# Weighing both halves of a selective-scan state on VectorE, with GpSimd left to make the drives

**Trace summary.** The page is one execution under the profiler, slowest core; times in us unless marked ns, Lnnn a source line. Parts: engine busy times, 40 slices in busy tenths (PEclk is TensorE's granted clock), DMA queues, the critical chain, the costliest instruction groups (busy, mean ns, idle before and its releaser), DMA issues.

```text
span 205.3 us, 1960 instructions
## 1 busy us (share of the span) xinstructions
PE 154.6 (75%) x596; PEld 81.9 (40%) x596; DVE 167.4 (82%) x254; ACT 87.3 (43%) x139; POOL 137.1 (67%) x98
## 2 busy tenths in 40 slices
PE   8879930199668890948186986999788949998954
PEld 8745730144222430314032632244333425696543
DVE  0757399999994889999997895999999972858783
ACT  2396932036278573333142524645573230035401
POOL 6422729678997993999699879999999550300040
PEclk9999995569999999699958998899999988889999
DMA  6610079810280163055009006505000000000011
GB/s 205 252 13 0 16 220 426 300 77 0 93 316 0 29 235 161 0 203 209 0 14 391 5 0 201 207 0 191 13 0 3 0 0 2 0 3 0 0 51 51
DMA packets 5499, 19.96 MB, mean 97 GB/s; under 512 B 671, under 2 KB 2721, under 8 KB 3570
## 3 DMA queue, kind: packets, MB, share of 16 engines
q1 hardware_dynamic: 5106, 18.63, 24.7%
q10 hardware_dynamic: 288, 1.15, 1.6%
q0 software_dynamic: 96, 0.07, 0.3%
HBM read 19.19 MB, written 0.66 MB: 97 GB/s over the span
## 4 chain that ended last, share of the span: by engine, by line
DVE 35%; issue 26%; PE 14%; POOL 11%; DMA 6%; ACT 5%; DVEq 1%; SPq 0%; POOLq 0%
DVE state L724 15%; POOL drive L337 6%; DVE hc L734 5%; PE y_ps L1025 4%; DMA ssm_sb<-in_pack_ssm_dram 3%; POOL hc L347 3%; DVE bc_parts L686 3%; DVE u L670 3%; ACT sel L512 2%; PE w L989 2%; PE y_ps L1019 2%; DMA b_bc<-bc_rows_dram 2%; DVE drive L714 2%; PE c_ps L1009 1%; ACT k_big L562 1%
## 5 line engine op out<-in xcount | busy, mean ns | idle before, releaser
L337 POOL TENSOR_TENSOR drive<-dtu,b_bc 128x1024 f32<-128x1024 f32 x31 | 73.8, 2384 | 13.0 <-DVE state L724 12.6
L724 DVE TENSOR_TENSOR_SCAN state<-decay,drive 128x512 f32<-128x512 f32 x64 | 74.5, 1203 | 6.3 <-ACT decay L506 6.0
L506 ACT ACTIVATE decay<-dt,a_neg 128x496 f32<-128x496 f32 x64 | 42.7, 675 | 62.1 <-DVE state L724 59.9
L1025 PE MATMUL y_ps<-hc,ssm_sb 128*128 128x512 f32 x124 | 65.7, 654 | 0.9 <-POOL hc L347 0.8
L1009 PE MATMUL c_ps<-bc_parts,sel 96*128 96x512 bf16 x32 | 13.4, 419 | 38.8 <-DVE hc L734 26.2
L347 POOL TENSOR_TENSOR hc<-state,c_bc 128x512 f32<-128x512 f32 x31 | 39.6, 1277 | 0.0
L1025 PEld LDWEIGHTS y_ps<-hc,ssm_sb 128*128 128x128 f32 x124 | 24.8, 208 | 27.4 <-issue 21.8
L324 POOL TENSOR_TENSOR ln_rstd<-ln_var,half_neg 128x4 f32<-128x4 f32 x6 | 6.2, 1028 | 37.3 <-DVE ln_var L640 37.3
L1009 PEld LDWEIGHTS c_ps<-bc_parts,sel 96*128 96x128 bf16 x32 | 3.2, 100 | 57.6 <-DVE hc L734 42.0
L734 DVE TENSOR_TENSOR hc<-state,c_ps 128x512 f32<-128x512 f32 x33 | 21.8, 662 | 1.4 <-PE c_ps L1009 1.3
L670 DVE SCALAR_TENSOR_TENSOR u<-w,ssm_sb,u 128x496 f32<-128x496 f32 (+2 forms) x12 | 8.0, 710 | 3.1 <-ACT u L445 3.0
(11 more groups left out here) (185 smaller groups left out, 223.4 us busy)
## 6 DMA issues: line engine op xcount, KB each, us to landing
c_bc<-bc_rows_dram SPq DMA_DIRECT2D x8, 1024.0 KB, 4.7
b_bc<-bc_rows_dram SPq DMA_DIRECT2D x7, 1024.0 KB, 4.8
att_sb<-in_pack_att_dram ACTq DMA_DIRECT2D x1, 707.0 KB, 6.7
ssm_sb<-in_pack_ssm_dram SPq DMA_DIRECT2D x1, 646.0 KB, 7.2
x_sb<-in_x_dram SPq DMA_DIRECT2D x2, 256.0 KB, 5.8
b_bc<-bc_rows_dram SPq DMA_DIRECT2D x2, 256.0 KB, 3.8
b_bc<-bc_rows_dram SPq DMA_DIRECT2D x1, 512.0 KB, 5.1
ada_sb<-in_pack_ada_dram ACTq DMA_DIRECT2D x1, 418.5 KB, 3.6
```

Of the source, the lines that this page charges most:

```text
L337: tt(drive[:, i % RD, :, :], dtu[c][:, :, :], b_bc[:, i // GROUP % RG, i % GROUP, :].unsqueeze(1).broadcast_to([P, HALVES, CT]), ALU.mult)\
L506: A(batches(decay[h][:, :])[:, :, 1:S], batches(dt[c][:, h, :])[:, :, 1:S], ACT.Exp, scale=a_neg[:, h * N + n:h * N + n + 1]).then_inc(s[" ...
L724: V.tensor_tensor_scan(state[:, i % RH, h, :], decay[h][:, :], drive[:, i % RD, h, :], 0.0, ALU.mult, ALU.add)\
L1025: last = mm(y_ps[h][:, :], ident, hc[:, i % RC, h, :], start=False, stop=(n == N - 1))
```

**Old kernel.**

| | before |
|---|---|
| time, median of 2 runs | 207.69 us (206.47 to 208.9) |
| the profiled execution's own time | 207.13 us |
| its span in the trace | 205.3 us |
| VectorE (DVE) busy | 167.4 us, 82% |
| GpSimd (POOL) busy | 137.1 us, 67% |
| TensorE (PE) busy | 154.6 us, 75% |
| ScalarE (ACT) busy | 87.3 us, 43% |
| chain that ended last, by engine | DVE 35%, issue 26%, PE 14%, POOL 11%, DMA 6%, ACT 5% |
| TensorE's mean granted clock | 0.916 of full speed |

**Task.**

```python
def step(h, inp):
    dt_t, B_t, C_t, u_t = inp
    dA = jnp.exp(dt_t[:, :, None] * A)
    h = h * dA + (dt_t * u_t)[:, :, None] * B_t[:, None, :]
    y = jnp.einsum('bdn,bn->bd', h, C_t)
    return (h, y)
...
_, ys = jax.lax.scan(step, h0, seq)
y = jnp.transpose(ys, (1, 0, 2)) + u * D_param
```

**Change tried.** VectorE now weighs both halves of a step in one operation of 128 x 1024 elements, which reads the C row in PSUM twice; only the very last step is weighed half by half, as before. GpSimd's `weigh_side` is gone, and so are the buffer `c_bc` and the eight DMA loads that filled it; only the N rows of B are copied to DRAM, instead of the 2N rows of B and C. The waits on `hc_side` become waits on `hc_ready`.

```diff
-        bc_rows = shared("bc_rows", [BCR, CT])
+        bc_rows = shared("bc_rows", [N, CT])
...
-        c_bc = sb("c_bc", [P, RG, GROUP, CT])
...
-            def spread_c(k):
-
-                c, n = k * GROUP // N, k * GROUP % N
-                if k >= RG:
-                    sync.wait_ge(s["hc_side"], GROUP * (k - RG + 1))
-                sync.dma_start(c_bc[:, k % RG, :, :], bc_dram[c][N + n:N + n + GROUP, :].partition_broadcast(P))\
-                    .then_inc(c_in[k], 16)
...
-            def weigh_side(i):
-
-                gp.wait_ge(c_in[i // GROUP], 16)
-                gp.wait_ge(s["scan_done"], HALVES * (i + 1))
-                if i >= RC:
-                    gp.wait_ge(s["y_mm"], i - RC + 1)
-                tt(hc[:, i % RC, 1, :], state[:, i % RH, 1, :], c_bc[:, i // GROUP % RG, i % GROUP, :], ALU.mult)\
-                    .then_inc(s["hc_side"], 1)
...
                 if i + LEAD < CHUNKS * N:
                     drive_step(i + LEAD)
-                if i > 0:
-                    weigh_side(i - 1)
...
-                A(bc_rows[c][:, :], bc_banks[c][0:BCR, :], ACT.Copy).then_inc(s["rows_ready"], 1)
+                A(bc_rows[c][:, :], bc_banks[c][0:N, :], ACT.Copy).then_inc(s["rows_ready"], 1)
...
                 if i >= RH:
-                    dve.wait_ge(s["hc_side"] if h else s["hc_ready"], i - RH + 1)
+                    dve.wait_ge(s["hc_ready"], i - RH + 1)
...
-            def weigh(i, halves=(0,)):
+            def weigh(i):
 
                 dve.wait_ge(s["c_mm"], i + 1)
                 if i >= RC:
                     dve.wait_ge(s["y_mm"], i - RC + 1)
-                for h in halves:
-                    dve.wait_ge(s["scan_done"], HALVES * i + h + 1)
-                    V.tensor_tensor(hc[:, i % RC, h, :], state[:, i % RH, h, :], c_ps[:, :], ALU.mult)\
-                        .then_inc(s["hc_ready"], 1)
+                dve.wait_ge(s["scan_done"], HALVES * (i + 1))
+                V.tensor_tensor(hc[:, i % RC, :, :], state[:, i % RH, :, :],
+                                c_ps[:, :].unsqueeze(1).broadcast_to([P, HALVES, CT]), ALU.mult).then_inc(s["hc_ready"], 1)
...
-            weigh(CHUNKS * N - 1, range(HALVES))
+            for h in range(HALVES):
+                weigh_half(CHUNKS * N - 1, h)
...
-                    pe.wait_ge(s["hc_side"] if h else s["hc_ready"], i + 1)
+                    pe.wait_ge(s["hc_ready"], i + 1)
```

More of the change, by code:

```diff
@@ L179, in mamba_attention_kernel @@
         hc = sb("hc", [P, RC, HALVES, CT])
-        bc_dram = [nc.dram_tensor(f"bc_rows_dram{c}", [BCR, CT], fp32) for c in range(CHUNKS)]
+        bc_dram = [nc.dram_tensor(f"bc_rows_dram{c}", [N, CT], fp32) for c in range(CHUNKS)]
         warm_in = sb("warm_in", [P, P])
@@ L215, in mamba_attention_kernel @@
         b_in = [sem(f"b_in{k}") for k in range(len(B_LOADS))]
-        c_in = [sem(f"c_in{k}") for k in range(CHUNKS * N // GROUP)]
         bc_out = [sem(f"bc_out{c}") for c in range(CHUNKS)]
@@ L221, in mamba_attention_kernel @@
             bc_mm rows_ready bc_top bc_rest_ready bc_mid bc_ready dtr_mm dtr_ready dt_mm sp_abs sp_exp_ready sp_ready dt_ready
-            dtu_ready drive_ready drive_first hc_side decay_zeroed decay_ready scan_done c_mm hc_ready y_mm
+            dtu_ready drive_ready drive_first decay_zeroed decay_ready scan_done c_mm hc_ready y_mm
             g_ready proj_mm gated_ready x1_ready x1b_ready stat1 aggr1 var1 away1 rstd1 shift1 hat1 hat1_T x1n_ready
@@ L290, in _ @@
                 spread_b(k)
-            spread_c(0)
             spread_b(3)
-            spread_c(1)
             for k in (2, 3):
                 spread_b(k + 2)
-                spread_c(k)
             rows_out(1)
@@ L731, in weigh, with weigh_half @@
                     dve.wait_ge(s["y_mm"], i - RC + 1)
-                for h in halves:
-                    dve.wait_ge(s["scan_done"], HALVES * i + h + 1)
-                    V.tensor_tensor(hc[:, i % RC, h, :], state[:, i % RH, h, :], c_ps[:, :], ALU.mult)\
-                        .then_inc(s["hc_ready"], 1)
+                dve.wait_ge(s["scan_done"], HALVES * (i + 1))
+                V.tensor_tensor(hc[:, i % RC, :, :], state[:, i % RH, :, :],
+                                c_ps[:, :].unsqueeze(1).broadcast_to([P, HALVES, CT]), ALU.mult).then_inc(s["hc_ready"], 1)
+            def weigh_half(i, h):
+                dve.wait_ge(s["c_mm"], i + 1)
+                dve.wait_ge(s["y_mm"], i - RC + 1)
+                dve.wait_ge(s["scan_done"], HALVES * i + h + 1)
+                V.tensor_tensor(hc[:, i % RC, h, :], state[:, i % RH, h, :], c_ps[:, :], ALU.mult)\
+                    .then_inc(s["hc_ready"], 1)
             def gate_z(c):
```

**After the run.** Slower: a run takes 2.5% more time than it did.

| | before | after |
|---|---|---|
| time, median (runs) | 207.34 us (10) | 213.33 us (11) |
| lowest to highest | 206.47 to 212.16 | 211.01 to 215.99 |
| ratio after/before, 95% interval | | 1.0249 [1.0197, 1.0302] |
| span of the profiled execution | 205.3 us | 210.9 us |
| VectorE busy | 167.4 us | 177.8 us |

The kernel became slower by 6.0 us between the medians. The ratio compares only executions in the chip's faster state, while the medians take in all of them, so it is 1.0249 and not 213.33/207.34. That the kernel is slower is clear; whether by more than 2% is not quite settled, as the interval begins at 1.0197.

A forecast was written before the change was run, and what follows sets the result against it. VectorE, busy 126.46 of 137.00 us in the scan stage, was taken to set most of its pace. The terms 207.7 + 18 - 7 - 4 = 214.7 us, with a slightly earlier first load, gave 214 us, range 207.5 to 219.

The forecast's parts named there:

- The step that added 18.0 us for the second half: VectorE, scan stage: 31 weighings grow from 512 to 1024 elements, second half estimated at the same 0.58 us, +18.0 us.
- The step that gave back 7 us of idle time as waits on GpSimd: VectorE's 10.5 us idle in the scan stage: largest pieces read as waits on GpSimd, an estimated 7 us recovered.
- the 2.7 us idle that the prediction read as waits on GpSimd: VectorE idle between 116 and 128 us in the scan stage, 2.7 us, counted among the waits on GpSimd.
- The step that gave back 4 us of held operations: VectorE operations ending just as a GpSimd one does (film constants, casts, dtu): 4 us back, GpSimd idle about a third.
- The step that kept DMA and TensorE off the path: Scan stage: vanishing loads of C hardly on the chain of waits; PE, busy 98 us of 137, stays off the path.
- The step that left the rest alone: The tail after the scans: claimed unchanged, with no time added or removed.
- The earlier first load: Start of the kernel: a slightly earlier first load takes the sum from 214.7 to 214 us.
- The rival, that GpSimd was the real pace and the kernel would end at 207 us,: Scan stage: VectorE's busy time hides waiting; nearly all 10.5 us idle and some 8 us held return; no separate chance given.

**Why the prediction was right, and which of its steps were not.**

The forecast was 214 us, slower, in a range from 207.5 to 219; the measured median is 213.33 against 207.34, 6.0 us slower, with a ratio of 1.0249 (95% interval 1.0197 to 1.0302).

**The main cause.** The change moves work to VectorE, which already set the pace of the scan stage (from the first scan to the last weighing, 31 to 167 us in the kernel before). VectorE was busy 92% of that stage before and 96% after. Weighing both halves holds it 1.11 us in each of 31 steps where half 0 alone held it 0.58: 16.4 us more. That this is what costs was shown directly: with half 1 left out of VectorE's operation, and no other engine's work altered, the changed kernel took 200.19 us, 13.1 us less. With the wide operation split in two narrow ones it took 215.33 us, so it is not the joining that costs, but VectorE's time.

**The step that added 18.0 us for the second half** was right in kind and 1.6 us too large. It took the second half at the full 0.58 us of a separate operation; in one operation of 1024 elements it costs 0.53.

**The step that gave back 7 us of idle time as waits on GpSimd** failed in both size and cause. The idle time fell by 4.2 us, from 9.9 to 5.7. And for the largest wait it was not GpSimd that had been waited for. The profile named ScalarE's decay as what ended this wait of 2.76 us, and the prediction read a GpSimd drive into it because the one from 62.00 us ended at about the same time, 64.34. That drive is for a scan two steps later. Counting the drives from the first, the scan that waited needs this one, which had landed at 56.77 us:

```profile
54.41 2.36 POOL L337 TENSOR_TENSOR drive<-dtu,b_bc 128x1024 f32<-128x1024 f32 x1 [0.49 <-DVE state L724]
```

ScalarE's timeline of the kernel before shows what the wait was:

```profile
59.04 1.28 ACT L451 ACT_TABLE_LOAD   x1
60.33 1.15 ACT L451 ACTIVATE u<-u 128x512 f32<-128x512 f32 x2
61.39 1.06 ACT L456 ACTIVATE z_s<-w 128x512 f32<-128x512 f32 x2
62.47 1.28 ACT L593 ACT_TABLE_LOAD   x1
63.77 1.27 ACT L506 ACTIVATE decay<-dt,a_neg 128x496 f32<-128x496 f32 x2
```

Two table loads and four activations stand between two pairs of decays, 4.7 us of ScalarE's own work, while VectorE runs dry after its weighing. In the changed kernel the same burst stands there, and the next scan starts at 65.02 instead of 64.47 us:

```profile
59.58 1.28 ACT L426 ACT_TABLE_LOAD   x1
60.87 1.15 ACT L426 ACTIVATE u<-u 128x512 f32<-128x512 f32 x2
61.93 1.07 ACT L431 ACTIVATE z_s<-w 128x512 f32<-128x512 f32 x2
63.01 1.28 ACT L568 ACT_TABLE_LOAD   x1
64.31 1.27 ACT L481 ACTIVATE decay<-dt,a_neg 128x496 f32<-128x496 f32 x2
```

VectorE's wait is 1.70 us instead of 2.76 because its two longer weighings fill 1.06 us of it. The runs bear this out from both sides. With half 1 not weighed and GpSimd still relieved, the wait was 2.76 us again and the stage's idle time 10.2 us. With GpSimd's weighing put back beside VectorE's wide one, the wait was 1.69 us and the idle time 3.6 us. So this wait went with VectorE's load, not with GpSimd's.

Two other waits did shrink with GpSimd's relief. The one of 2.21 us at 128 us had a GpSimd link in it: ScalarE waited for a short chain of layer-norm operations on GpSimd, which started at 124.28, behind a weighing of half 1, though VectorE had delivered its input at 123.33. It shrank to 0.83 us, and to 1.36 with half 1 not weighed. The one of 1.43 us at 110.66 was for TensorE's sum `y_ps`: TensorE had done nothing from 98.4 to 103.6 us, while VectorE was on the film constants that GpSimd held up, and then took 3.62 us for four products that elsewhere take 1.88, at a granted clock of 0.50 (103.6 to 107.4 us). It is in none of the traces after the change; that the held operations caused it is read from the timelines and not shown by a run of its own. With half 1 not weighed the two waits were 2.3 us shorter together, and the idle time was no lower than before only because others grew by 2.6 us, 1.5 of it behind TensorE products at a granted clock of 0.54. So GpSimd's relief returned at most about 2 us of waits, and not 7. Of the 2.7 us idle that the prediction read as waits on GpSimd between 116 and 128 us, 0.79 was a wait for the C row from TensorE (at 118.03).

**The step that gave back 4 us of held operations** was right in kind and a little too small: 6.3 us came back, and 1.3 were lost on two operations that took longer, 0.3 on a `dtu` and 1.0 on VectorE's `drive` before the second scan: 5.0 us net. Not all of it is GpSimd's lighter work: with its weighing put back, the operations that took 13.9 us before and 7.6 after the change (casts and subtractions for `bc_parts`, three film constants, `k_den`) took 10.9 us, so 3.0 of the 6.3 us had come back by a shift in time alone. GpSimd, expected idle about a third of the stage, was idle 42% of it (busy 82.03 of 142.00 us). In the kernel before, a product of 32 columns, `film_tmp`, ran from 97.13 to 99.51 us beside a GpSimd drive from 97.14 to 99.47. In the changed kernel the drive of that place (97.27 to 99.62) was just ending when `film_tmp` started, at 99.58, and it took 0.23 us; its neighbour `film_mul` was still held until that drive's end. The Trainium skill, "SBUF — State Buffer", section "Who interferes with whom", says that VectorE and GpSimd share a pair of SBUF ports as a lock held for a whole instruction, and names casts, tensor_scalar and operations with two SBUF inputs as those on VectorE that can contend; the trace agrees, the operations that shrank are of these kinds (`film_tmp` 2381 to 227 ns, `k_den` 757 to 175 ns). The same section says that an operation with at most one SBUF input, outside the modes that use two ports, does not contend; the trace agrees here too: the weighing, which reads C from PSUM, took 1196 ns per 1024 elements beside idle or busy GpSimd alike, 1197 with the weighing put back on GpSimd.

**The step that kept DMA and TensorE off the path.** The loads were off it: put back alone they left the kernel at 213.31 us. TensorE was not wholly off it: where VectorE waited for the spread C row, it lost 1.3 us before (0.79 and 0.48) and 3.2 us after (1.61, 0.26, 0.61, 0.70), which cuts the recovered idle time. The largest of these waits followed TensorE's products for the skip term (`u` times `diag_d`); they took 3.45 us in the changed kernel and 1.96 us in the kernel before. Over these products the granted clock was 0.53 in the changed kernel (111.5 to 114.7 us), near the lower of TensorE's two levels, 1.2 GHz, and 1.00 before (112.1 to 113.9), the level of 2.4 GHz. With the loads alone put back the clock was low there too, 0.51 (111.8 to 115.2 us); with GpSimd's weighing put back they took 1.95 us at 1.00, and the wait was absent. TensorE had stood idle 2.46 us ahead of them in the changed kernel and 1.54 us before, but 2.46 us also in the run where they ran at full clock; why the clock was low in one and not in the other is open. The prediction had no term for it.

**The step that left the rest alone.** The part behind the scans was taken as unchanged; it took 37.3 us instead of 37.9. The earlier first load was booked as 0.7 us: the first scan did start 0.76 us earlier, but the second started 0.20 us later, at 33.72 against 33.52, since VectorE's `drive` between them took 1.0 us longer.

**The sum.** Its three terms were off by 1.6, 2.8 and 1.0 us, and these errors nearly cancel: 18 - 7 - 4 = 7.0 us was forecast and 16.4 - 4.2 - 5.0 = 7.2 us found in the stage. That the total came so close is luck; that the kernel became slower is not, as the first term alone outweighs what came back.

**The rival, that GpSimd was the real pace and the kernel would end at 207 us,** asked for nearly all of 10.5 us of idle time and some 8 us of held time to come back. 4.2 and 6.3 us came back, and the kernel ended 6 us above that.

**What GpSimd's relief was worth.** Beside a VectorE that weighs both halves, 2.7 us (215.98 with its weighing put back, 213.31 with the loads alone). Beside a VectorE that weighs one half, 7.2 us (207.44 to 200.19). The traces point to where GpSimd's operations happen to fall against VectorE's few sensitive ones, without an experiment that moved them alone: the held operations named above took 13.9 us in the kernel before, 10.9 with GpSimd's weighing put back, 7.6 after the change.

**What to carry to other kernels.**

Price an operation moved onto the busiest engine at what it holds the engine from start to start (0.53 us here for 512 more columns), and expect a relieved neighbour to return only the waits and held operations that are its own. Idle time of the busy engine shrinks when that engine gets more work, since a fixed burst elsewhere (here ScalarE's, with two table loads) is then covered. So it must not be booked as a gain of the other engine. Where the profile names a releaser, look at that engine's own timeline, and count which step an operation belongs to, before blaming a third engine's operation that ends at the same moment.

**What the runs showed of the hardware that was not expected.**

A VectorE operation of 32 columns took 2381 ns beside a GpSimd operation of 2.33 us and 227 ns without one; the scans of 512 columns kept their 1203 ns mean in both kernels. And 31 weighings of 1.3 us put back on GpSimd, 40 us of its time, cost the kernel only 2.7 us.

A change of ScalarE's function table showed as a load of 1.28 us with the next activation starting 0.01 us behind it (59.04 + 1.28 = 60.32, then 60.33). The Trainium skill, "ScalarE: Activation LUTs", section "What ACT_TABLE_LOAD costs", gives about 1283 ns for the load and about 1380 ns of drain on top; the load agrees with this trace, and a drain of that length is not seen around these two loads, so the measurement decides here. Even so, the pair costs ScalarE 2.56 us in one place.
